# Token mixer of a hybrid block: mixes read from PSUM, norm scale and bias folded in

**Profile.** How to read it: one execution, slowest core, us unless ns; L and a number is a source line. 1 busy time by engine, 2 the same in 40 slices (tenths; PEclk the granted TensorE clock), 3 DMA queues, 4 the chain that set the end, 5 groups by cost and what they waited for, 6 DMA issues and landing times. The chain is left out here.

```text
span 1016.3 us, 21340 instructions
## 1 busy us (share of the span) xinstructions
PE 895.6 (88%) x7942; PEld 727.7 (72%) x7942; DVE 855.3 (84%) x1400; ACT 524.0 (52%) x868; POOL 595.8 (59%) x759
## 2 busy tenths in 40 slices
PE   3799999999999589999999947978864899999998
PEld 2678878878887468888888833444433688888897
DVE  5587877878777479999999769999993799999986
ACT  2477677776765444454444356554322444444432
POOL 4446536422120267777776458798866677777763
PEclk9999999999999789999999969999886999999999
DMA  9100000000000000000000000000000000000000
GB/s 284 56 2 2 3 2 3 2 2 3 2 3 2 2 1 1 1 1 2 1 1 1 1 1 1 0 1 0 2 0 1 0 17 22 22 17 22 22 21 32
DMA packets 14628, 14.13 MB, mean 14 GB/s; under 512 B 2498, under 2 KB 14272, under 8 KB 14528
## 3 DMA queue, kind: packets, MB, share of 16 engines
q1 hardware_dynamic: 14528, 12.79, 4.0%
HBM read 8.59 MB, written 4.19 MB: 13 GB/s over the span
## 5 line engine op out<-in xcount | busy, mean ns | idle before, releaser
L253 PE MATMUL psum<-guT_hi,f_hi 128*128 128x512 f32 (+1 forms) x384 | 156.6, 408 | 13.8 <-DVE f_lo L1206 13.6
L401 POOL TENSOR_TENSOR f_y<-f_in,f_inv 128x960 f32<-128x960 f32 (+2 forms) x72 | 118.6, 1648 | 57.5 <-DVE f_inv L1239 57.5
L255 PE MATMUL psum<-guT_hi,f_lo 128*128 128x512 f32 (+1 forms) x384 | 145.5, 379 | 0.0
L254 PE MATMUL psum<-guT_lo,f_hi 128*128 128x512 f32 (+1 forms) x384 | 145.4, 379 | 0.0
L409 POOL TENSOR_TENSOR f_q<-f_q,f_s 128x960 f32<-128x960 f32 (+2 forms) x72 | 118.7, 1649 | 4.9 <-DVE f_q L1255 4.9
L658 ACT ACTIVATE f_hi<-psum 128x1024 fp32r<-128x1024 f32 x56 | 57.4, 1026 | 85.4 <-PE psum L903 85.4
L1374 DVE TENSOR_REDUCE a_max<-psum 128x4 f32<-128x512 f32 x128 | 84.6, 683 | 18.7 <-PE psum L1048 18.7
L638 ACT ACTIVATE f_in<-xres,f_small 128x256 f32<-128x256 f32 x64 | 38.5, 602 | 117.3 <-POOL f_small L385 117.3
L253 PEld LDWEIGHTS psum<-guT_hi,f_hi 128*128 128x128 f32 x384 | 73.0, 190 | 35.6 <-DVE f_lo L1206 26.2
L747 ACT ACTIVATE a_E<-a_E 128x512 f32<-128x512 f32 x128 | 76.9, 627 | 39.0 <-DVE a_E L1383 38.6
L458 POOL TENSOR_SCALAR a_small<-a_small 128x1 f32<-128x1 f32 x32 | 7.1, 222 | 150.3 <-DVE a_small L1351 150.1
(11 more groups left out here) (208 smaller groups left out, 2654.6 us busy)
## 6 DMA issues: line engine op xcount, KB each, us to landing
xres<-in_L_attn_a_x_dram SPq DMA_DIRECT2D x8, 512.0 KB, 6.7
out_dram<-xres SPq DMA_DIRECT2D x32, 128.0 KB, 1.7
dn_nat<-in_L_ffn_w_down_dram SPq DMA_DIRECT2D x1, 704.0 KB, 9.8
gu_nat<-in_L_ffn_w_gate_dram SPq DMA_DIRECT2D x1, 640.0 KB, 7.4
gu_nat<-in_L_ffn_w_up_dram SPq DMA_DIRECT2D x1, 640.0 KB, 7.2
aq_nat<-in_L_attn_a_Wq_dram SPq DMA_DIRECT2D x1, 256.0 KB, 3.9
ak_nat<-in_L_attn_a_Wk_dram SPq DMA_DIRECT2D x1, 256.0 KB, 4.4
av_nat<-in_L_attn_a_Wv_dram SPq DMA_DIRECT2D x1, 256.0 KB, 4.6
```

The costliest lines, as they stand in the source:

```text
L253: pe.matmul(dst, lhs[0], rhs[0], start=first, stop=False)
L254: pe.matmul(dst, lhs[0], rhs[1], start=False, stop=False)
L255: return pe.matmul(dst, lhs[1], rhs[0], start=False, stop=last)
L401: pool.tensor_tensor(blocks(f_y[g % 2][:, c]), blocks(f_in[g % 2][:, c]), per_block(f_inv[:, b], b.stop - b.start), ALU.mult).then_inc(F[" ...
```

**Timings so far.**

| | us |
|---|---|
| median of 3 runs | 1019.83 (1019.19 to 1020.37) |
| the profiled execution, its own time | 1018.28 |
| span in the trace | 1016.3 |
| TensorE matmul busy | 895.6 (88%) |
| VectorE (DVE) busy | 855.3 (84%) |
| GpSimd (POOL) busy | 595.8 (59%) |
| ScalarE (ACT) busy | 524.0 (52%) |

**Computes.**

```python
x = layernorm(x) * g + b
last_x = pad(x[:, :-1], ((0, 0), (1, 0), (0, 0)))
k = (x * time_mix_k + last_x * (1.0 - time_mix_k)) @ Wk.T
v = (x * time_mix_v + last_x * (1.0 - time_mix_v)) @ Wv.T
r = (x * time_mix_r + last_x * (1.0 - time_mix_r)) @ Wr.T
td = exp(time_decay)
# over the tokens t:
den = den * td + exp(k[t])
num = num * td + exp(k[t]) * v[t]
wkv[t] = num / (den + 1e-8)
out = sigmoid(r) * wkv @ Wo.T
```

**Patch.**

- The transposed x stays in PSUM, and `m_y` and `m_d` are gone. With the mix weight w, the mix w(gx + b) + (1 - w)(gx' + b), where x' is the token before, is computed as (wg)x + [(1 - w)g x' + b].
- ScalarE computes the bracket for each of the three mixes from PSUM, shifted by one column, into `m_old` (`old`, six per chunk, in place of two `affine` and two `scaled`). Its first column comes from GpSimd (`first_column`), with the last column of the chunk before kept in `m_z` (`last_column`).
- VectorE makes all three mixes, with x from PSUM and the bracket from SBUF. GpSimd's `difference` and `mix_value` are gone.
- The transposes of a chunk wait for all mixes and `old` of the chunk before. The denominator goes to a tile of its own, `m_dd`.
- The orders of the operations on all engines are new, with smaller offsets.
- Three small products of weights are added in the first stage.

```diff
@@ -90,6 +90,9 @@
         dnT = (sb("dnT_hi", [P, IC, D], F32R), sb("dnT_lo", [P, IC, D], F32R))
         bvec = sb("bvec", [P, 6, DC])
         onem = sb("onem", [P, 3, DC])
+        gain_new = sb("gain_new", [P, 3, DC])
+        gain_old = sb("gain_old", [P, 3, DC])
+        bias_new = sb("bias_new", [P, 3, DC])
...
@@ -119,11 +122,13 @@
         m_rs = sb("m_rs", [P, TPC], F32, sm)
         m_shift = sb("m_shift", [P, TPC], F32, sm)
         m_xn = sb("m_xn", [P, TPC, D], F32, sm)
-        m_y = [sb(f"m_y{i}", [P, DC, CH + 1], F32, sm) for i in range(2)]
-        m_d = sb("m_d", [P, DC, CH], F32, sm)
+        m_z = sb("m_z", [P, DC], F32, sm)
+        m_first = sb("m_first", [P, 3, DC], F32, sm)
+        m_old = sb("m_old", [P, 3, DC, CH], F32, sm)
         m_mix = [sb(f"m_mix{i}", [P, DC, CH], F32, sm) for i in range(3)]
         m_ek = sb("m_ek", [P, DC, CH], F32, sm)
         m_er = sb("m_er", [P, DC, CH], F32, sm)
+        m_dd = sb("m_dd", [P, DC, CH], F32, sm)
         m_v = sb("m_v", [P, DC, CH], F32, sm)
...
@@ -566,24 +571,24 @@
                 pool.wait_ge(M["mean"], n + 1)
                 pool.tensor_tensor(m_shift[:, :], m_nm[:, :], m_rs[:, :], ALU.mult).then_inc(M["shift"], 1)
 
-            def difference(n, c):
-                if not 0 <= n < NCH:
-                    return
-                y = m_y[n % 2]
-                pool.wait_ge(MC["y"][c], n + 1)
-                if n % 2:
-                    pool.wait_ge(MC["carry"][c], n // 2 + 1)
-                else:
-                    pool.wait_ge(M["zero"], 1)
-                for name in ("mixk", "mixr", "mv"):
-                    wait(pool, MC[name][c], n)
-                pool.tensor_tensor(m_d[:, c, :], y[:, c, 1:CH + 1], y[:, c, 0:CH], ALU.subtract).then_inc(MC["d"][c], 1)
-
-            def mix_value(n, c):
-                if not 0 <= n < NCH:
-                    return
-                pool.wait_ge(MC["mv"][c], n + 1)
-                pool.tensor_tensor(m_mix[1][:, c, :], m_mix[1][:, c, :], m_y[n % 2][:, c, 0:CH], ALU.add).then_inc(MC["mixv"][c], 1)
+            def first_column(n):
+                if not 0 <= n < NCH:
+                    return
+
+                out = m_old[:, :, :, 0:1].rearrange("p j c o -> p j (c o)")
+                for c in range(DC):
+                    for name in ("mixk", "mixv", "mixr"):
+                        wait(pool, MC[name][c], n)
+                if n % 2 == 0:
+                    pool.tensor_scalar(out, bias_new[:, :, :], 0.0, None, ALU.add).then_inc(M["first"], 1)
+                    return
+                for c in range(DC):
+                    pool.wait_ge(MC["z"][c], n // 2 + 1)
+                wait(pool, M["first"], n)
+                pool.tensor_tensor(m_first[:, :, :], onem[:, :, :], m_z[:, :].unsqueeze(1).broadcast_to([P, 3, DC]),
+                                   ALU.mult).then_inc(M["firsta"], 1)
+                pool.wait_ge(M["firsta"], n // 2 + 1)
+                pool.tensor_tensor(out, m_first[:, :, :], bvec[:, 5:6, :].broadcast_to([P, 3, DC]), ALU.add).then_inc(M["first"], 1)
...
-            for s in range(NCH + 11):
-                residual(s - 11, 1)
-                residual(s - 11, 0)
-                ratio(s - 9, 1)
-                weigh_value(s - 8, 0)
-                mix_value(s - 7, 0)
-                difference(s - 6, 1)
-                difference(s - 6, 0)
-                ratio(s - 9, 0)
-                rstd(s - 3)
-                shift(s - 3)
-                weigh_value(s - 7, 1)
-                mix_value(s - 6, 1)
+            for s in range(NCH + 8):
+                weigh_value(s - 5, 0)
+                rstd(s - 2)
+                ratio(s - 6, 1)
+                shift(s - 2)
+                ratio(s - 6, 0)
+                residual(s - 8, 1)
+                first_column(s - 3)
+                weigh_value(s - 5, 1)
+                residual(s - 7, 0)
...
-            def affine(n, c):
-                if not 0 <= n < NCH:
+            def last_column(n, c):
+                if not 0 <= n < NCH:
+                    return
+                if n % 2:
                     return
                 act.wait_ge(MC["xT"][c], n + 1)
-                for name in ("d", "mixk", "mixr", "mixv"):
-                    wait(act, MC[name][c], n - 1)
-                wait(act, MC["carry"][c], n // 2)
-                act.activation(m_y[n % 2][:, c, 1:CH + 1], bank[4 + c][:, :], ACT.Identity, bias=bvec[:, 5, c:c + 1],
-                               scale=bvec[:, 4, c:c + 1]).then_inc(MC["y"][c], 1)
-
-            def carry(n, c):
-                if not 0 <= n < NCH:
-                    return
-                if n % 2 == 0:
-                    return
-                act.wait_ge(MC["y"][c], n)
-                for name in ("d", "mixk", "mixr", "mixv"):
-                    wait(act, MC[name][c], n - 1)
-                act.activation(m_y[1][:, c, 0:1], m_y[0][:, c, CH:CH + 1], ACT.Copy).then_inc(MC["carry"][c], 1)
-
-            def scaled(n, c):
-                if not 0 <= n < NCH:
-                    return
-                act.wait_ge(MC["d"][c], n + 1)
-                for o in range(DC):
-                    wait(act, MC["v"][o], n)
-                act.activation(m_mix[1][:, c, :], m_d[:, c, :], ACT.Copy, scale=bvec[:, 2, c:c + 1]).then_inc(MC["mv"][c], 1)
+                wait(act, M["firsta"], n // 2)
+                act.activation(m_z[:, c:c + 1], bank[4 + c][:, CH - 1:CH], ACT.Copy, scale=bvec[:, 4, c:c + 1]).then_inc(MC["z"][c], 1)
+
+            def old(n, j, c):
+                if not 0 <= n < NCH:
+                    return
+                act.wait_ge(MC["xT"][c], n + 1)
+                wait(act, MC[("mixk", "mixv", "mixr")[j]][c], n)
+                act.activation(m_old[:, j, c, 1:CH], bank[4 + c][:, 0:CH - 1], ACT.Identity, bias=bvec[:, 5, c:c + 1],
+                               scale=gain_old[:, j, c:c + 1]).then_inc(MC["old"][c], 1)
...
-                wait(act, MC["rec"][c], n)
+                wait(act, MC["dd"][c], n)
                 act.activation(m_er[:, c, :], bank[c][:, :], ACT.Exp, scale=-1.0).then_inc(MC["er"][c], 1)
...
-            for s in range(NCH + 11):
-                affine(s - 5, 1)
-                exp_key(s - 7, 0)
-                normalise(s - 4, 0)
-                carry(s - 5, 1)
-                normalise(s - 4, 1)
-                copy_value(s - 7, 0)
-                copy_value(s - 7, 1)
-                copy_out(s - 10, 0)
-                scaled(s - 6, 1)
-                exp_gate(s - 7, 1)
-                gate_plus_one(s - 7, 1)
-                copy_out(s - 9, 1)
-                scaled(s - 6, 0)
-                exp_gate(s - 7, 0)
-                gate_plus_one(s - 7, 0)
-                exp_key(s - 6, 1)
-                affine(s - 5, 0)
-                carry(s - 5, 0)
+            for s in range(NCH + 8):
+                old(s - 4, 1, 1)
+                exp_key(s - 5, 1)
+                last_column(s - 4, 0)
+                exp_key(s - 5, 0)
+                copy_out(s - 8, 1)
+                old(s - 4, 0, 0)
+                old(s - 4, 2, 1)
+                copy_value(s - 5, 0)
+                last_column(s - 4, 1)
+                old(s - 4, 1, 0)
+                old(s - 4, 2, 0)
+                copy_out(s - 7, 0)
+                normalise(s - 3, 0)
+                exp_gate(s - 5, 1)
+                normalise(s - 3, 1)
+                gate_plus_one(s - 5, 1)
+                copy_value(s - 5, 1)
+                exp_gate(s - 5, 0)
+                gate_plus_one(s - 5, 0)
+                old(s - 3, 0, 1)
...
@@ -1134,7 +1128,10 @@
                 if not 0 <= n < NCH:
                     return
                 pe.wait_ge(M["xn"], 2 * (n + 1))
-                wait(pe, MC["y"][c], n)
+                for name in ("mixk", "mixv", "mixr", ):
+                    wait(pe, MC[name][c], n)
+                wait(pe, MC["old"][c], 3 * n)
+                wait(pe, MC["z"][c], (n + 1) // 2)
                 for i in range(TPC):
                     m = pe.transpose(bank[4 + c][:, i * P:(i + 1) * P], m_xn[:, i, c * P:(c + 1) * P], ident[:, :])
                 m.then_inc(MC["xT"][c], 1)
...
-            for s in range(NCH + 11):
-                project(s - 7, 0, 0)
-                turn(s - 5, 0)
-                project(s - 7, 1, 0)
-                project(s - 7, 1, 1)
-                project_out(s - 9, 1)
-                project_out(s - 9, 0)
-                project(s - 7, 2, 1)
-                project(s - 7, 2, 0)
-                project(s - 6, 0, 1)
-                turn(s - 4, 1)
+            for s in range(NCH + 8):
+                project(s - 5, 1, 0)
+                project(s - 5, 1, 1)
+                project_out(s - 7, 0)
+                project(s - 5, 2, 1)
+                project_out(s - 7, 1)
+                project(s - 5, 2, 0)
+                project(s - 4, 0, 1)
+                turn(s - 3, 1)
+                turn(s - 3, 0)
+                project(s - 4, 0, 0)
```

(63 more changed lines are left out.)

**Estimate beforehand.** The prediction took VectorE to bound the token mixer, its operations lengthened by contention with GpSimd over SBUF. Gains of 5 (mixes), 9 (scans and denominators) and 1 (first mix) summed to 15 us, giving 1005 us, range 995 to 1014.

**Outcome.** The kernel now needs 1.5% less time.

| | before | after |
|---|---|---|
| median, us | 1019.64 (1019.19 to 1020.37, 4 runs) | 1004.17 (1003.65 to 1007.45, 4 runs) |
| span in the trace, us | 1016.3 | 1001.9 |

The ratio is 0.9854, with a 95% interval of 0.9832 to 0.9876. The kernel is 15.5 us faster, about 1.5%.

A forecast was written before the change was run, and what follows sets the result against it.

The forecast's parts named there:

- VectorE is the limit of the stage: Token mixer: VectorE busy all 20.00 us of a mid-stage slice, GpSimd 17.05, TensorE 18.14, so VectorE's list sets the time.
- Mixes: 48 from PSUM at some 0.68 us, 5 us gained over 32 from SBUF: VectorE's mixes in the token mixer: 32 x 1.186 = 38.0 us before, 48 x 0.68 = 32.6 us after, a gain of 5.
- Scans and denominators lose 9 us of contention: VectorE's SBUF operations in the mixer: with two fifths of GpSimd's traffic gone, about 9 of 22 us should go.
- The 22 us of excess: Contention in VectorE's mixer operations before: about 14 us over 32 scans, at least 7.5 us over 16 denominators.
- A shorter chain to the first mix, 1 us: Start of the mixer: the first mix loses GpSimd's 1.4 us difference from its chain, gaining 1 us or so.
- The danger named, waits of the new dataflow that eat the 15 us: Mixer transposes wait for all three mixes: 2.5 us VectorE wait in each of eight chunks gives 1025 us; slower 0.07.

**Why the predicted time was right, and which of its terms were not.**

**The main cause.** VectorE sets the pace of the mixer, and those of its operations that read two operands from SBUF (mixes before, denominators, scans) are held up when they begin while GpSimd works on SBUF: 16 of the 32 mixes before began so and took 1.00 to 1.75 us, the other 16 took 0.72 to 0.74 us. The change makes most of this overlap harmless: GpSimd does less, its work falls beside reciprocals and mixes, and the mixes now read x from PSUM and are not held up (29 of 48 begin beside a GpSimd operation, none takes more than 0.76 us). VectorE's mixes, denominators and scans fell from 107.9 to 84.3 us in spite of 16 more mixes. With the mixes' x taken from a tile in SBUF, and all else as in the new kernel, the time was 1020.30 us against 1004.17 us: the gain is gone, and the mixes, which took up to 1754 ns instead of at most 760, account for it (17.1 us more busy time).

The Trainium skill says this on the page "SBUF — State Buffer", section "Who interferes with whom": VectorE and GpSimd share one pair of SBUF ports as an exclusive lock; a VectorE instruction with two SBUF inputs contends with a GpSimd instruction that reads SBUF, and one with at most one SBUF input, outside the two-port modes, does not; who issues first goes on, and the other waits. The traces show neither the ports nor the two-port modes, but they agree with the rest: when one scan per chunk was moved in VectorE's order, a scan issued 0.25 us behind a GpSimd product took 2.09 us instead of 1.2 while the product kept its 1.27 us; reciprocals, with one SBUF input, took 3312 to 3340 ns before, though GpSimd worked beside all 16; mixes with one operand in PSUM took at most 760 ns.

Point by point:

- **VectorE is the limit of the stage: right.** It was busy all of the 143.6 us from 620 us to its last reciprocal, and 126.2 of 127.5 us after the change.
- **Mixes: 48 from PSUM at some 0.68 us, 5 us gained over 32 from SBUF: right in kind, a little off in size.** They took 734 ns on the average, above the estimate of 0.61 to 0.70 us, so that by durations the gain is 2.8 us (32 x 1.186 = 38.0 against 48 x 0.734 = 35.2). Neighbouring mixes overlap a little in the trace, and the busy time of the group fell by 4.1 us (36.7 to 32.6). That 32.6 us is also the forecast's 48 x 0.68 is chance.
- **Scans and denominators lose 9 us of contention, taken as two fifths of 22 us because GpSimd does two fifths less: the mis-sized term.** They lost 19.5 us (71.2 to 51.7). The 22 us of excess were nearly right: the trace has 24 (51.0 us of scans against 32 x 1.15, and denominators of 20.2 us against 16 x 0.658). The share of it that goes was wrong. The forecast had reasoned from GpSimd's load alone and had passed over the new order. With the old kernel in its old order and only the two GpSimd operations made small, scans and denominators lost 9.5 us (71.2 to 61.7), which is the 9 us of the forecast; that kernel took 1007.95 us, against 1020.36 us for the unchanged one beside it. With the new kernel and GpSimd's old load put back, they still took only 55.3 us against the old kernel's 71.2, with the mixes' x from SBUF 51.3 us, and with both 52.9 us, so neither the load nor the PSUM operand explains it. So the other 10 us are put down to where GpSimd's work falls in the new order. The two shares depend on which comes first: at the old load the new order takes away 15.9 us (71.2 to 55.3), and the lighter load then only 3.6. That placement can do this was shown by moving one of the denominator's two scans per chunk: with nothing else changed the denominator's scans grew by 4.1 us and the kernel from 1004.17 to 1008.39 us.
- **A shorter chain to the first mix, 1 us: not found.** The first mix starts at 601.5 us, 601.3 before; as the first FFN began 0.6 us later in this trace, at most 0.4 us were gained. GpSimd's difference is gone from the chain, but ScalarE's new work stands in its place: four brackets and two one-column copies, from 598.32 to 601.40 us, come between the transposes and the first mix, and VectorE waits 1.85 us for them.
- **The danger named, waits of the new dataflow that eat the 15 us: small, but there.** VectorE's idle time from the first mix on rose from 1.7 to 7.4 us, so 5.7 us of the gain were given back. The largest wait, 4.4 us, is in the first chunk: two of the new ScalarE operations wait for the second chunk's transposes ahead of the first exponential, on which the first scan waits. The timelines of the kernel after, ScalarE and VectorE (start, duration, and in square brackets the wait before it in us and what ended it):

```profile
602.59 2.09 ACT L799 ACTIVATE m_xn<-xres,m_shift,m_rs 128x256 f32<-128x256 f32 x4
608.86 1.44 ACT L817 ACTIVATE m_old<-psum,bvec,gain_old 128x511 f32<-128x511 f32 x2 [4.17 <-PE psum L1136]
610.32 1.28 ACT L826 ACT_TABLE_LOAD   x1
611.61 1.08 ACT L826 ACTIVATE m_ek<-psum 128x512 f32<-128x512 f32 x2
```

```profile
612.24 2.34 DVE L1495 TENSOR_TENSOR_SCAN m_den<-td,m_ek 128x512 f32<-128x512 f32 x2 [4.36 <-ACT m_ek L826]
```

So the total of 15 us (15.5 measured) came from two errors that cancel: contention fell by 10 us more than forecast, and the idle time and the missing gain at the first mix took some 6 us of it back; the rest are small differences. That the forecast of 1005 us came within 1 us is luck, though the cause that it named, less contention over SBUF, is the right one. The range of 995 to 1014 us held the time.

**What to carry to other kernels.**

When one engine is full and its operations vary by a factor of two for the same shape, look at what the other engine does at the moment when the long ones begin, before moving work. Here an overlap of VectorE and GpSimd cost VectorE nothing where its instruction had at most one tile in SBUF as input (mixes from PSUM at most 760 ns): keep an operand in PSUM, or lay GpSimd's work beside the reciprocals. Then read the order of both engines together: how much GpSimd does tells only part of the cost, and when it does it tells another part.

**What the runs showed of the hardware.**

- For VectorE's 128x512 float32 mix, with the same instruction form, the undisturbed time is the same with an operand in PSUM or both in SBUF (645 and 646 ns minimum, 744 and 746 ns median); only the longest differ, 760 and 1754 ns. The per-partition scale of the mix lies in SBUF in both forms, and does not by itself make the PSUM form wait.
- The scan, whose first operand is one column of SBUF broadcast over 512 and whose second is a tile, is held up like the mix with two SBUF tiles: 2.09 us when issued behind a GpSimd product, 1.2 us alone.
- The delay is mutual: the GpSimd addition that started 1 us into that scan took 2.19 us instead of 1.27.
